# Blending strips of 16 rows: transposes over two groups, refinement spread in shorter steps

### What is the reference?

```python
compressed = jnp.einsum('bchw,oc->bohw', x, w_comp)              # 256 -> 64 channels
logits = lax.conv_general_dilated(compressed, w_gen, ...) + b_gen  # 3x3, 64 -> 9
kw = jax.nn.softmax(logits, axis=1)
kw = kw.reshape(B, H, W, K, K) * _hamming2d()
kw = kw / (kw.sum(axis=(-1, -2), keepdims=True) + 1e-08)
xp = jnp.pad(x, ((0, 0), (0, 0), (1, 1), (1, 1)), mode='reflect')
agg = jnp.zeros_like(x)
for i in range(K):
    for j in range(K):
        agg = agg + xp[:, :, i:i + H, j:j + W] * kw[:, i * K + j][:, None]
return x + (x - agg)
```

### What does the change do?

A transpose covers two groups (8 blocks) of a unit, so six transposes make a unit instead of eleven (the last has one group of three blocks); the ring of transposed groups holds three of them (six groups) instead of four groups. Masks stay one to a group. In the refinement the reciprocal is cut into eight pieces instead of five, and three of the four rows of `norm` move into rows of `coef`. A unit of a blend takes three refinement steps when it is the first half of a strip and four when it is the second, instead of four always. Which chunks run at once between blends, and which within a blend, also changes: before, image 1 had three chunks at once and three in blend 0, image 2 had three at once and three in blend 1, with image 3's first chunk in blend 1 and its other five in blend 2; after, image 1 has two at once and four in blend 0, image 2 four at once and two in blend 1, and image 3 two in blend 1 and four in blend 2.

```diff
-RING = 4
+TURN_GROUPS = 2
+TURNS = -(-GROUPS // TURN_GROUPS)
+RING = 3
...
+    def turn_of(img, u, p):
+
+        return (img * HALVES + u) * TURNS + p
+
+    def steps_through(turn):
+
+        unit, p = divmod(turn, TURNS)
+        return unit * GROUPS + min((p + 1) * TURN_GROUPS, GROUPS)
...
-            pe.wait_ge(turned_up, g + 1)
+            turn = turn_of(img, u, t // TURN_GROUPS)
+            pe.wait_ge(turned_up, turn + 1)
...
-            if g >= RING:
-                dve.wait_ge(blended, g - RING + 1)
-            n = blocks_of(t)
+            if n >= RING:
+                dve.wait_ge(blended, steps_through(n - RING))
+            t = p * TURN_GROUPS
+            blocks = min(TURN_GROUPS * GROUP, BLOCKS_W - t * GROUP)
             nc.vector.transpose(
-                turned[g % RING][:, 0:n].rearrange("p b c -> p (b c)"),
+                turned[n % RING][:, 0:blocks].rearrange("p b c -> p (b c)"),
                 bass.AP(x_rows[unit % SLOTS], PAD + t * GROUP_COLS - 1,
-                        [[XW, P], [ZC, n], [W, GS * QROWS], [1, IC]])).then_inc(turned_up, 1)
+                        [[XW, P], [ZC, blocks], [W, GS * QROWS], [1, IC]])).then_inc(turned_up, 1)
...
-                turn(img, *divmod(x, GROUPS))
+                u, t = divmod(x, GROUPS)
+                if t % TURN_GROUPS == 0:
+                    turn(img, u, t // TURN_GROUPS)
...
-        POW_PIECES = 5
+        POW_PIECES = 8
...
-            n0, n1, n2, n3 = (norm[:, k, 0:cols] for k in range(4))
+            n0 = norm[:, 0:cols]
+            n1, n2, n3 = (coef[:, KK - 3 + k, 0:cols] for k in range(3))
...
                 store_rows(nc.gpsimd, img, u, 0)
                 next(steps, None)
-                next(steps, None)
+                if u % CH:
+                    next(steps, None)
...
         at_once(refine(0, 0, CHUNKS))
-        at_once(refine(1, 0, CHUNKS // 2))
-        blend(0, refine(1, CHUNKS // 2, CHUNKS))
-        at_once(refine(2, 0, CHUNKS // 2))
-        blend(1, itertools.chain(refine(2, CHUNKS // 2, CHUNKS), refine(3, 0, 1)))
-        blend(2, refine(3, 1, CHUNKS))
+        at_once(refine(1, 0, 2))
+        blend(0, refine(1, 2, CHUNKS))
+        at_once(refine(2, 0, 4))
+        blend(1, itertools.chain(refine(2, 4, CHUNKS), refine(3, 0, 2)))
+        blend(2, refine(3, 2, CHUNKS))
         blend(3, iter(()))
```

More of the change, by code:

```diff
@@ L148, in build @@
     kw = [sb(f"kw_strip{b}", [P, OR * KW_PITCH + KW_TAIL], bf16) for b in range(KW_BUFS)]
-    shared = sb("shared", [P, max(RING * GROUP * P, 4 * W + WH * UNIT_ROWS * JK)])
-    turned = [shared[:, r * GROUP * P:(r + 1) * GROUP * P].rearrange("p (b c) -> p b c", c=P) for r in range(RING)]
+    shared = sb("shared", [P, max(RING * TURN_GROUPS * GROUP * P, 4 * W + WH * UNIT_ROWS * JK)])
+    turned = [shared[:, r * TURN_GROUPS * GROUP * P:(r + 1) * TURN_GROUPS * GROUP * P].rearrange("p (b c) -> p b c", c=P) for r in range(RING)]
     band = [sb(f"band{t}", [P, GROUP, OR, ZC]) for t in range(BANDS)]
@@ L170, in build @@
     pieces = sb("pieces", [P, PARTS * KK, CHUNK], bf16)
-    norm = sb("norm", [P, 4, CHUNK])
+    norm = sb("norm", [P, CHUNK])
     primer = sb("primer", [P, 32])
@@ L367, in blend @@
                 elif after[0] == "scan":
-                    sp.wait_ge(turned_up, step_of(img, u + 1))
+                    sp.wait_ge(turned_up, turn_of(img, u + 1, 0))
                     enter_scan(after[1], u % SLOTS)
@@ L495, in multiply @@
                 last = nc.tensor.matmul(
-                    o[:, :, b * ZC:(b + 1) * ZC], turned[g % RING][:, b, :],
+                    o[:, :, b * ZC:(b + 1) * ZC], turned[turn % RING][:, t % TURN_GROUPS * GROUP + b, :],
                     band[s % BANDS][:, b, :, :], start=True, stop=True, skip_group_check=True)
@@ L604, in blend @@
                 if u + SLOTS < HALVES or after[0] == "blend":
-                    act.wait_ge(turned_up, step_of(img, u + 1))
+                    act.wait_ge(turned_up, turn_of(img, u + 1, 0))
                     load_quarters(act, *((img, u + SLOTS) if u + SLOTS < HALVES else (after[1], u + SLOTS - HALVES)),
@@ L721, in mask_band, with turn @@
                 mask.unsqueeze(1).to_broadcast((P, blocks, OR * ZC)), ALU.mult).then_inc(banded, 1)
-        def turn(img, u, t):
-            g = step_of(img, u, t)
+        def turn(img, u, p):
+            n = turn_of(img, u, p)
             unit = img * HALVES + u
-            if t == 0:
+            if p == 0:
                 dve.wait_ge(strip_in[unit % SLOTS], 16 * QUARTERS * (unit // SLOTS + 1))
-            if g >= RING:
-                dve.wait_ge(blended, g - RING + 1)
-            n = blocks_of(t)
+            if n >= RING:
+                dve.wait_ge(blended, steps_through(n - RING))
+            t = p * TURN_GROUPS
+            blocks = min(TURN_GROUPS * GROUP, BLOCKS_W - t * GROUP)
             nc.vector.transpose(
-                turned[g % RING][:, 0:n].rearrange("p b c -> p (b c)"),
+                turned[n % RING][:, 0:blocks].rearrange("p b c -> p (b c)"),
                 bass.AP(x_rows[unit % SLOTS], PAD + t * GROUP_COLS - 1,
-                        [[XW, P], [ZC, n], [W, GS * QROWS], [1, IC]])).then_inc(turned_up, 1)
+                        [[XW, P], [ZC, blocks], [W, GS * QROWS], [1, IC]])).then_inc(turned_up, 1)
         def blend(img, before, after):
@@ L763, in _ @@
     def _(pool):
-        POW_PIECES = 5
-        STEPS_OF = [25 if 0 < wc < len(CHUNK_COLS) - 1 else 27 for wc in range(len(CHUNK_COLS))]
+        POW_PIECES = 8
+        STEPS_OF = [28 if 0 < wc < len(CHUNK_COLS) - 1 else 30 for wc in range(len(CHUNK_COLS))]
         def number(name, n):
@@ L838, in chunk @@
             step(nc.gpsimd.tensor_tensor(
-                whole_coef, weighed[:, :, 0:cols], norm[:, 0:1, 0:cols].to_broadcast((P, KK, cols)), ALU.mult))
+                whole_coef, weighed[:, :, 0:cols], n0.unsqueeze(1).to_broadcast((P, KK, cols)), ALU.mult))
             yield
```

### Where does the old version spend its time?

One profiled execution on the slowest core, in us unless ns is written; L12 is line 12 of the kernel. 1 busy time (PEld: TensorE's weight loads), 2 busy tenths in 40 slices (PEclk: granted clock), 3 DMA queues, 4 the chain that ended last, 5 costly groups with the idle time before them and its releaser, 6 DMA issues. The chain is left out here.

```text
span 2371.5 us, 44254 instructions
## 1 busy us (share of the span) xinstructions
PE 2213.1 (93%) x16128; PEld 1789.9 (75%) x16128; DVE 1570.0 (66%) x2967; ACT 899.9 (38%) x1761; POOL 1310.1 (55%) x1550
## 2 busy tenths in 40 slices
PE   8999999999859899999999977999989999999997
PEld 4555555555659899955559977999989888999997
DVE  1334344344648789925359866889878877998886
ACT  1222222222224355522225433444444444554544
POOL 1000599988979852249707865823878874222222
PEclk9999999999879999999999989999999999999998
DMA  9999999999979999999999999999999999999996
GB/s 388 355 345 341 366 327 379 394 340 371 246 219 381 378 360 413 410 418 364 336 311 331 399 337 339 341 390 380 358 389 394 402 351 354 408 398 396 392 383 276
DMA packets 174058, 857.17 MB, mean 361 GB/s; under 512 B 25952, under 2 KB 36400, under 8 KB 107648
## 3 DMA queue, kind: packets, MB, share of 16 engines
q1 hardware_dynamic: 77888, 419.09, 47.6%
q0 software_dynamic: 48384, 292.11, 32.1%
q10 hardware_dynamic: 47616, 143.68, 17.5%
HBM read 562.70 MB, written 292.03 MB: 360 GB/s over the span
## 5 line engine op out<-in xcount | busy, mean ns | idle before, releaser
L495 PEld LDWEIGHTS bank<-band,shared 128*128 128x128 f32 x11008 | 1360.8, 195 | 130.0 <-issue 91.8
L495 PE MATMUL bank<-band,shared 128*128 128x108 f32 x11008 | 1358.9, 277 | 103.8 <-ACT out_rows L590 100.4
L590 ACT COPY out_rows<-bank 128x432 f32<-128x432 f32 (+1 forms) x1408 | 703.4, 510 | 822.7 <-PE bank L495 579.8
L732 DVE STREAM_TRANSPOSE shared<-x_rows 128x512 f32<-128x512 f32 (+1 forms) x1408 | 896.7, 674 | 2.2 <-PE bank L495 2.2
L718 DVE TENSOR_TENSOR band<-bank,const_sb 128x432 f32<-128x432 f32 (+1 forms) x704 | 420.0, 597 | 254.0 <-PE bank L481 247.2
L393 PE MATMUL bank<-x_rows,comp_sb 128*64 128x512 f32 x2048 | 499.0, 609 | 14.3 <-DMA x_rows<-x 13.7
L550 ACT COPY shared<-bank 128x512 f32<-128x512 f32 x256 | 150.1, 586 | 604.7 <-PE bank L393 586.0
L407 PEld LDWEIGHTS bank<-gen_sb,shared 128*128 128x128 f32 x2048 | 250.4, 191 | 164.1 <-issue 143.6
L830 POOL TENSOR_TENSOR norm<-norm,const_sb 128x17 f32<-128x17 f32 (+2 forms) x120 | 369.5, 3079 | 7.2
L302 POOL DMA_DIRECT2D out<-out_rows x256 | 148.0, 578 | 399.8 <-ACT out_rows L590 352.9
L896 POOL TENSOR_TENSOR out_rows<-out_rows 128x288 f32<-128x288 f32 x240 | 176.9, 737 | 250.2 <-ACT out_rows L590 245.1
(11 more groups left out here) (44 smaller groups left out, 772.0 us busy)
## 6 DMA issues: line engine op xcount, KB each, us to landing
x_rows<-x SPq DMA_DIRECT2D x256, 1024.0 KB, 9.8
out<-out_rows POOLq DMA_DIRECT2D x240, 1024.0 KB, 14.9
x_rows<-x SPq DMA_DIRECT2D x256, 512.0 KB, 14.5
x_rows<-x ACTq DMA_DIRECT2D x256, 512.0 KB, 9.8
planes<-map_rows ACTq DMA_DIRECT2D x96, 96.0 KB, 8.1
out<-out_rows POOLq DMA_DIRECT2D x8, 1152.0 KB, 11.9
kw_strip<-coefs SPq DMA_DIRECT2D x56, 144.0 KB
out<-out_rows POOLq DMA_DIRECT2D x8, 896.0 KB, 15.3
```

What stands on the lines that cost most here:

```text
L495: last = nc.tensor.matmul(o[:, :, b * ZC:(b + 1) * ZC], turned[g % RING][:, b, :], band[s % BANDS][:, b, :, :], start=True, stop=True, ski ...
L590: nc.scalar.copy(out_rows[buf][:, :, t * GROUP_COLS:t * GROUP_COLS + cols], blend_ps[g % OUT_BANKS][:, 0:OR * GROUP_COLS].rearrange("p (y ...
L732: nc.vector.transpose(turned[g % RING][:, 0:n].rearrange("p b c -> p (b c)"), bass.AP(x_rows[unit % SLOTS], PAD + t * GROUP_COLS - 1, [[XW ...
```

### How long did it take before?

| what | value |
|---|---|
| the profiled execution, time / span | 2373.29 us / 2371.5 us |
| PE busy | 2213.1 us (93%) |
| DVE busy | 1570.0 us (66%) |
| ACT busy | 899.9 us (38%) |
| POOL busy | 1310.1 us (55%) |
| mean granted TensorE clock | 0.97 |
| DMA moved | 857.17 MB, mean 361 GB/s |
| transpose of a group, 128x512 / of a last group, 128x384 | 686 ns / 553 ns |
| mask of a group, 128x432 | 607 ns |
| the reciprocal (`pow`, 16 to 18 columns), each of five in a chunk | about 3.08 us |
| TensorE from one spread to the next (two steps) in blend 0, nothing late | 1.98 us |

### Faster or slower?

Change in run time: -1.4%.

The changed kernel takes 2344.2 us (median of four runs, 2340.56 to 2347.21) against 2377.41 us before: a ratio of 0.9861, 95% interval 0.9847 to 0.9875, 33 us less. The forecast was 2349 us, in a range of 2328 to 2367.

A forecast was written before the change was run, and what follows sets the result against it. The prediction took TensorE to set the pace in a flowing blend, at 1.98 us for two steps. Its terms summed as 2377 - 8 - 30 - 6 + 11 = 2344 us, stated as 2349 for possible store waits, range 2328 to 2367.

The forecast's parts named there:

- the stall: Start of blend 0: GpSimd, held by image 1's third chunk, would be free at 626 us, returning 27 us.
- small waits behind it: After the start of blend 0: later small waits would shrink too, returning perhaps 3 us.
- Transposes over two groups: In the blends: a lighter VectorE and a deeper ring should return about 8 us over all, TensorE setting the pace.
- GpSimd's other changes: Blend 2 and its end: about 6 us gained from fewer waits for carries, 11 us lost to later coefficients.
- shorter reciprocals and a lighter blend 2: Last three blends: shorter reciprocals and four chunks instead of five in blend 2 take about 6 us from carry waits.
- the later coefficients: End of blend 2: coefficients end in unit 29 instead of 28, some 11 us later, put at 11 us lost.
- the forecast's way to the other side: Start of blend 3: late coefficients hold SyncE's strip loads, costing some 40 us; about 2385 us; chance of slower 0.05.
- The reserve for stores: Last three blends: 97 us of store waits stay; part of the gain may turn into more, so 2349 not 2344 us.

### Why was the prediction right, and where it was not?

**The main cause.** GpSimd is one stream of instructions. In the kernel before, image 1's third chunk of refinement stood ahead of blend 0 in that stream, and ran from 626 to 670 us, while blend 0 began at about 629 us. The first stores and carries of blend 0 stood behind it, so ScalarE waited 29.9 us for a carry, and TensorE 27.0 us for ScalarE's banks. Moving that one chunk into the steps dealt out within blend 0, and nothing else, took the kernel from 2371.63 to 2340.08 us (ratio 0.9859), and the whole change measures 0.9861. The forecast said 27 us for the stall and 3 for small waits behind it; 31.6 were measured. That step held in mechanism, and in size for the chunk moved by itself. With only that chunk put back, the changed kernel took 2358.88 us (ratio 0.9938): the wait for the carry is there again (28.6 us) and blend 0 is 29.5 us longer, but the stretches after it are about 10 us shorter, so that the chunk costs about 18 us there. No run shows why.

**Transposes over two groups: the step that failed.** The forecast was that fewer, longer transposes and a deeper ring would return about 8 us. With the transposes over two groups and their ring alone the kernel took 4.7 us more (2376.34 against 2371.63 us; ratio 1.0018, 1.0007 to 1.0028). Two things were wrong in it.
- VectorE was not as tight as said. The forecast added 2 x 686 + 607 = 1979 ns beside TensorE's 1.98 us for two steps. But VectorE's instructions overlap at their ends. VectorE's timeline of blend 3 with transposes of one group (the kernel with GpSimd's part alone):

```profile
2099.08 1.29 DVE L732 STREAM_TRANSPOSE shared<-x_rows 128x512 f32<-128x512 f32 x2
2100.54 0.61 DVE L718 TENSOR_TENSOR band<-bank,const_sb 128x432 f32<-128x432 f32 x1 [0.16 <-PE bank L481]
2101.06 0.70 DVE L732 STREAM_TRANSPOSE shared<-x_rows 128x512 f32<-128x512 f32 x1
```

  Two transposes in a row take 1.29 us and not 1.37, the next one starts 0.52 us after a mask of 0.61, and VectorE then stands 0.16 us, waiting for TensorE's spread. A transpose of two groups takes 1232 ns, so a pair saves 0.06 us of time on the engine and not 0.14; busy time of all transposes fell by 41 us (896.7 to 856.2), not by 95. The size of the single instruction was right: 1.22 us forecast, 1.232 measured. The Trainium skill, VectorE: DVE Perf Modes, in its section on the TRN2 errata, says that an instruction pays a fixed latency once, so that one large tile pays it once and many small ones each time. The trace agrees for the mean of one instruction (2 x 686 against 1232 ns), while the instructions that follow one another here overlap by part of it.
- The likely cost is granularity: a matmul that needs the first group waits for both. Weight loads that waited for a transpose went from 21 us in 21 waits to 67.6 us in 194 over the kernel, and in blend 3 from none to 14.6 us. The ring's depth did not matter there: transposes waited 1.1 us for a free place in it before and after, masks 34.2 and 47.6 us for a spread, and by the order of the program such a mask ties VectorE to TensorE's spread two steps earlier. No run parted the length of the transpose from the ring.

**GpSimd's other changes: a term of the wrong size and sign.** The forecast had 6 us gained by shorter reciprocals and a lighter blend 2, and 11 us lost by the later coefficients ahead of blend 3: together 5 us lost. All that the change does on GpSimd, without the transposes, took 38.1 us off (2333.58 us) and the moved chunk alone 31.6, so everything else on GpSimd, the later coefficients included, gains 6.5 us.
- The gain is larger than 6 us and lies elsewhere. Blend 2, with four chunks instead of five, took 386.8 us against 383.6 with the chunk moved alone; blend 1 took 369.3 against 386.1. TensorE's waits for ScalarE in blend 1 fell from 30.1 to 17.2 us: from 14.7 to 9.2 behind a carry held by a load that GpSimd waits for, and from 15.3 to 8.0 where ScalarE waits for stores. The reciprocal's pieces did shorten, from about 3.08 us to 2.13, and eight short waits for carries in blend 1 went (10.9 us), but TensorE had lost nothing behind those. What the pieces, the pacing and the partition each gave was not tried apart. In the kernel before, too, 17.3 of the 31 us of waits for carries that the forecast counted on were one wait behind such a load, that of image 3's first chunk, which a shorter reciprocal does not touch:

```profile
1478.74 1.03 POOL L810 TENSOR_TENSOR weighed<-raw,const_sb 128x84 f32<-128x84 f32 x3 [23.08 <-DMA raw<-planes]
1479.84 0.79 POOL L896 TENSOR_TENSOR out_rows<-out_rows 128x288 f32<-128x288 f32 x1
```

- The loss was about half as large. TensorE's longest wait for coefficients at that crossing grew from 5.3 to 10.1 us. Blend 2's last store of coefficients was issued 36 us before blend 3's first output copy in the kernel before (1973.8 against 2010.1 us) and 31 us in the changed one (1941.7 against 1972.9). The strip loads behind them on SyncE's queue, the forecast's way to the other side, held no one: blend 3 shows no wait for a strip.

**The reserve for stores.** The 97 us of waits for stores in the last three blends were said to stay, and five us of the gain were thought to turn into more of them, hence 2349. These waits fell instead, from 96.7 to 37.2 us there and from 145.7 to 68.4 us over the kernel.

So the sum, 2344 us, met the measured 2344.2 by luck, since two errors cancel: the transposes came out 13 us worse than their term, and GpSimd's other changes 11 us better than theirs, with 2 us more at the stall. This reckoning adds up parts measured one after another, from the chunk on; as the chunk is worth 31.6 us by itself and about 18 in the changed kernel, the parts are not independent. The main term, the stall, was right by itself.

### What carries over to other kernels?

An engine that issues stores and also does background work is a serial stream: look at what stands ahead of the first store when a stage begins, and move that work behind it. A load that such a stream waits for holds the stores and carries behind it as well: one still costs TensorE 9.3 us in blend 1 of the changed kernel, and no run here asks for it earlier. One wait of 27 us in the list of waits, with its time window, said more than any share of busy time. Merging instructions on an engine that has slack gained nothing here (4.7 us were lost), and delays the consumer of the first half; where instructions already overlap, the sum of their means overstates what merging saves.

### What did the runs show of the hardware?

- Back-to-back VectorE instructions overlap: two transposes of 686 ns mean took 1.29 us from the start of the first to the end of the second, and a transpose started 0.52 us after the start of a mask of 0.61 us.
- GpSimd's reciprocal of 17 columns (3068 ns) and of 11 columns (2128 ns) give, worked out from the two, about 157 ns a column and about 0.4 us fixed; cutting it from five pieces to eight raised its total from 369.5 to 398.4 us.
- The granted TensorE clock was lower around the stall: from 680 to 700 us of the kernel before, where TensorE stood until 696.5 us, it was 0.50 (the lower level, 1.2 GHz), and 0.99 in the 20 us behind it. Over blend 0 it went from 0.94 to 0.99 when the wait of 27 us was gone; blend 3, where TensorE hardly stood, has 1.00 before and after.
